# Attention: score matmuls in another order, a result copy one step later, and stacks that come in two halves

### Which function is being tuned?

```python
# layer 0, latent attention                                   # layer 1
scores = einsum('bhsl,bhtl->bhst', q_lat, c) / sqrt(L)         # scores = einsum('bsnh,btnh->bnst', k, q) / sqrt(32)
scores = where(tril, scores, -inf)                             # scores = triu(scores) - 10000 * tril(ones, k=-1)
w = softmax(scores, axis=-1)                                   # attn = softmax(scores, axis=2)
oh = einsum('bhst,bhtd->bhsd', w, v)                           # out = einsum('bnkq,bknh->bqnh', attn, v)
```

### What does the change do?

It has three parts. The five `score1` matmuls of the third pair (`h` = 2) are issued one after each `score2` of that pair instead of after all four, and the wait for the next half-item's stack stands after the first `score2`. The copy of the last half-item's second result moves from behind step 1 to behind step 2 on ScalarE. The stack of an odd half-item (`p` = 1, from `i` = 1) is loaded in two sets of 12 DMAs of 64 KB each: columns 0 to 511 as soon as step 7 of the odd half-item before has been issued by `score2`, columns 512 to 1023 when the whole stack used to start; `score1` waits for the second set ahead of its ninth matmul.

```diff
+            def half(i, c):
+                cols = slice(c * QC, (c + 1) * QC)
+                for r, (x, y) in enumerate(((qh, kh), (qh, kl), (ql, kh))):
+                    for part, to in ((x, qs[1]), (y, ks[1])):
+                        for a in range(HP):
+                            src = part[64 + HD * a:64 + HD * a + HD, cols].bitcast(F32)
+                            sp.dma_start(to[HD * r:HD * r + HD, a, cols].bitcast(F32), src
+                                         ).then_inc(s_st[1] if c else s_st_half, 16)
...
             for i in range(1, NI):
                 for p in range(2):
+                    if p == 1:
+                        sp.wait_ge(s_s2, item_base(i - 1, 1, N_S2) + HP * (STEPS.index((1, 3)) + 1))
+                        half(i, 0)
                     sp.wait_ge(s_s2, item_base(i, p, N_S2) - N_S2)
-                    stack(i, p)
+                    if p == 1:
+                        half(i, 1)
+                    else:
+                        stack(i, p)
...
+            def ahead_score(m, u):
+                if m % 2 and m > 1 and u == len(S1_UNITS[0]):
+                    pe.wait_ge(s_st[1], m // 2 * (16 * DMAS) + 16 * DMAS)
+                score1(m, u)
...
                     for s in (2 * h, 2 * h + 1):
                         for a in range(HP):
                             score2(i, p, s, a)
-                            if ahead and AHEAD[h - 1]:
-                                score1(*ahead.pop(0))
-                    if nxt is not None and AHEAD[h] and not AHEAD[h - 1]:
-                        pe.wait_ge(s_st[nxt[1]], nxt[0] * (16 * DMAS) + 16 * DMAS)
+                            if nxt is not None and AHEAD[h] and not AHEAD[h - 1] and s == 2 * h and a == 0:
+                                if nxt[1] == 0 or nxt[0] == 0:
+                                    pe.wait_ge(s_st[nxt[1]], nxt[0] * (16 * DMAS) + 16 * DMAS)
+                                else:
+                                    pe.wait_ge(s_st_half, nxt[0] * (16 * DMAS))
+                            if ahead:
+                                ahead_score(*ahead.pop(0))
                     for m, u in ahead:
-                        score1(m, u)
+                        ahead_score(m, u)
...
-                    if s == 1 and prev is not None:
+                    if s == 2 and prev is not None:
                         store(*prev, 1)
```

More of the change, by code:

```diff
@@ L801, in attention @@
     PS1, PS2, POD = (psum[0], psum[1], psum[7], psum[6]), psum[2:5], psum[5]
-    s_st = [sem(f"{name}_stack{p}") for p in range(2)]
+    s_st, s_st_half = [sem(f"{name}_stack{p}") for p in range(2)], sem(f"{name}_stack_half")
     s_res, s_inv, s_div, s_ohi, s_olo = ld.s_res, ld.s_inv, ld.s_div, ld.s_ohi, ld.s_olo
```

### Where does the old version spend its time?

How to read it: one execution, slowest core, us unless ns; L and a number is a source line. 1 busy time by engine, 2 the same in 40 slices (tenths; PEclk the granted TensorE clock), 3 DMA queues, 4 the chain that set the end, 5 groups by cost and what they waited for, 6 DMA issues and landing times. The chain is left out here.

```text
span 2087.0 us, 26139 instructions
## 1 busy us (share of the span) xinstructions
PE 1878.1 (90%) x8776; PEld 1319.2 (63%) x8776; DVE 1153.5 (55%) x2604; ACT 789.1 (38%) x1516; POOL 490.8 (24%) x627
## 2 busy tenths in 40 slices
PE   6996999999865999689979999998989999999996
PEld 4564555555645777447855555554758888888885
DVE  5566666666575445294336666664754444444443
ACT  2243666666162455331005666665052112121110
POOL 0002334442512333110002334332501111111110
PEclk8987999999986999899988999999989999999998
DMA  7103334343452566791022434434330000000002
GB/s 285 61 1 78 90 88 118 86 105 94 182 230 87 193 209 213 259 354 36 1 49 54 108 85 98 102 83 126 140 138 1 30 31 31 31 0 30 31 1 81
DMA packets 73053, 209.75 MB, mean 101 GB/s; under 512 B 19168, under 2 KB 19808, under 8 KB 67680
## 3 DMA queue, kind: packets, MB, share of 16 engines
q1 hardware_dynamic: 66688, 187.71, 29.3%
q0 software_dynamic: 6240, 20.45, 2.9%
HBM read 113.48 MB, written 35.65 MB: 71 GB/s over the span
## 5 line engine op out<-in xcount | busy, mean ns | idle before, releaser
L1054 ACT ACTIVATE at_pt<-bank 128x512 f32<-128x512 f32 (+3 forms) x768 | 323.4, 496 | 207.4 <-PE bank L983 206.9
L1090 DVE CUSTOM_DVE_ANT_0 bank<-bank,neg_row 128x128 f32<-128x128 f32 (+3 forms) x512 | 241.8, 514 | 219.5 <-PE bank L948 219.4
L983 PE MATMUL bank<-at_qs,at_ks 128*128 128x512 f32 (+3 forms) x768 | 266.8, 387 | 28.7 <-ACT at_pt L1054 26.1
L973 PE MATMUL bank<-at_pt,at_ve 128*64 128x512 f32 (+3 forms) x1536 | 290.3, 499 | 0.0
L948 PE MATMUL bank<-at_ks,at_qs 96*128 96x512 f32 (+3 forms) x768 | 242.7, 374 | 37.3 <-DMA at_ks<-at_kh 34.4
L983 PEld LDWEIGHTS bank<-at_qs,at_ks 128*128 128x128 f32 x768 | 139.1, 191 | 172.0 <-issue 74.1
L883 POOL TENSOR_SCALAR_AFFINE_SELECT at_pt<-at_pt 128x256 f32<-128x256 f32 x256 | 110.3, 432 | 458.7 <-ACT at_pt L1054 456.9
L1924 PE MATMUL bank<-h_l1b_hi,ffn_whi 128*128 128x512 f32 x512 | 200.1, 391 | 8.1 <-DVE h_l1b_lo L2054 8.1
L1924 PE MATMUL bank<-h_l1b_hi,ffn_wlo 128*128 128x512 f32 x512 | 199.8, 390 | 0.0
L1924 PE MATMUL bank<-h_l1b_lo,ffn_whi 128*128 128x512 f32 x512 | 199.8, 390 | 0.0
L2066 POOL TENSOR_TENSOR ffn_hidlo<-ffn_hid,ffn_hidhi 128x512 fp32r<-128x512 f32 x64 | 82.6, 1290 | 474.7 <-ACT ffn_hidhi L1973 474.7
(11 more groups left out here) (317 smaller groups left out, 3356.2 us busy)
## 6 DMA issues: line engine op xcount, KB each, us to landing
moe_wo<-in_L_ffn_wo SPq DMA_DIRECT2D x39, 512.0 KB, 4.0
at_qs<-at_qh SPq DMA_DIRECT2D x128, 128.0 KB, 2.3
at_ks<-at_kh SPq DMA_DIRECT2D x128, 128.0 KB, 2.4
wmod<-in_L_wmod SPq DMA_DIRECT2D x12, 1024.0 KB, 11.2
at_ks<-at_kl SPq DMA_DIRECT2D x64, 128.0 KB, 2.4
at_qs<-at_ql SPq DMA_DIRECT2D x64, 128.0 KB, 2.3
k_l<-inverse SPq DMA_DIRECT2D x64, 128.0 KB, 2.7
moe_wi<-in_L_ffn_wi SPq DMA_DIRECT2D x8, 1024.0 KB, 7.9
```

The costliest lines, as they stand in the source:

```text
L973: mm = nc.tensor.matmul(POD[64 * a:64 * a + 64, at:QC], ve[p][:, tb, a, :], pt[s % PTS][:, a, at:QC], start=(tb == 0), stop=(tb == 4 * c + 3))
L983: nc.tensor.matmul(PS2[u % 3][:, at:QC], ks[p][:, a, tb * P:(tb + 1) * P], qs[p][:, a, c * QC + at:(c + 1) * QC], start=True, stop=True).t ...
L1054: nc.scalar.activation(pt[s % PTS][:, a, at:QC], PS2[u % 3][:, at:QC], ACT.Exp).then_inc(s_exp, 1)
L1090: nc.vector.tensor_tensor_reduce(out=here, in0=here, in1=t.neg_row[:, QC - n:QC], scale=-1.0, scalar=3e38, op0=ALU.add, op1=ALU.min, accum ...
```

### How long did it take before?

| what | before |
|---|---|
| median of 3 runs | 2088.73 us (2084.09 to 2092.99) |
| the profiled execution: own time, span | 2088.71 us, 2087.0 us |
| PE busy | 1878.1 us, 90% |
| DVE busy | 1153.5 us, 55% |
| ACT busy | 789.1 us, 38% |
| POOL busy | 490.8 us, 24% |
| mean granted TensorE clock | 0.949 |

### What was predicted before the run?

TensorE was taken as the limit, busy 28 to 29 of each 30 us. 16 items at 1.05 us (16.8) plus 14 at 0.1 (1.4) gave 18 us, so 2071 us, 0.9% faster; range 2061 to 2083.

### Did it help?

| what | before | after |
|---|---|---|
| median of 12 runs | 2088.35 us | 2079.49 us |
| lowest to highest | 2084.09 to 2092.99 | 2076.46 to 2084.39 |
| the profiled execution: own time, span | 2088.71, 2087.0 us | 2084.24, 2082.5 us |
| PE busy | 1878.1 us | 1879.8 us |
| mean granted TensorE clock | 0.949 | 0.948 |

What follows compares the result with a forecast made beforehand.

Steps and rivals of the forecast that it cites:

- Spreading the five row scores: Third pair: three of five narrow scores done before the fourth transposed score's start at 320.09, saving about 0.7 us.
- Moving the result copy one step later: Second pair, ScalarE: the 0.48 us wait before the fourth transposed score mostly goes; 0.35 us gained.
- The odd stacks' first halves: Odd stacks' loads: first halves go out some 11 us earlier, second halves needed only in the fourth pair; no stall.
- The even stacks land 0.6 us after the early wait begins: Third pair: whole even stack lands about 319.8, TensorE stalls 0.6 us, ends near 321.2 instead of 321.55; average 0.1 us gained.
- The slower sequence of issues: Even stacks' loads with the last pair of issues at 339.23, landing at 342.25: third pair ends about 0.2 us later.
- The way to the other side: SyncE's queue: twelve more issues per item land stacks 1 us later; 30 items lose 0.5 us, 2104 us; slower by over 0.5%: 0.05.

### Why the forecast came out at twice the gain

The main cause of the measured 8.9 us: in the third pair of attention's half-items, five narrow row scores (128 to 384 columns) now stand between and behind four wide transposed ones. Where the next stack is there in time this shortens the pair from 3.43 to 2.78 us and the half-item from 21.5 to 20.8, 16 times, about 11 us. It needs both the new order and the early halves. With the order changed but the odd stacks loaded whole, the kernel took 2089.5 us, as before the change (ratio 1.0003). With the odd halves kept but the row scores behind the transposed ones again, it took 2083.8, against 2086.2 for the kernel before beside it (ratio 0.9986, no clear difference). The other 14 half-items, whose next stack is even and still comes whole, lose 0.42 us each in the mean (21.73 to 22.15 us in the profiled executions). Below, a half-item is called odd or even after that next one.

The forecast of 18 us failed in two steps. It counted 0.35 us in every odd half-item for the result copy's move, which brought 0.03. And it counted that the even half-items, with their wait moved ahead of three transposed scores, would gain 0.1 us each; they lost. In terms of its sum, the odd ones were to bring 16 x 1.05 = 16.8 us (0.35 in the second pair, 0.7 in the third) and brought 16 x 0.69 = 11.0; the even ones were to bring 14 x 0.1 = 1.4 us and cost 5.9 in the profiled execution. That execution is 4.8 us above the median. In the profiled execution with the copy put back (2077.6 us), which had the same early waits and no fall of the clock behind them, the even half-items cost 2.2 us against before. So the even ones' part of the miss is 3.6 to 7.3 us, the copy's about 5. There is luck in how well 11.0 fits: added up, the odd half-items of the two profiles differ by 11.4 us, but only because a fall of the clock that struck one of them before (2.4 us) happens to cancel the slow start of the second stage after (2.3 us over the first stage's).

Point by point:

- *Spreading the five row scores saves about 0.7 us in the third pair, because three of them are done before ScalarE releases the fourth transposed score.* Right: 0.65. That score still starts 1.25 us into the pair, as before, with three row scores in front of it now and no idle time, where TensorE idled 0.28 us; this moves 0.35 us of row scores out of the tail (320.43 to 320.78 before). The rest of the saving was not in the forecast: in the bunch the fifth row score waited for its bank until VectorE had reduced the first, so it started 0.32 us behind the fourth, and now 0.12. The Trainium skill ("TensorE: Matmul & The Clock Gate", "Step-by-step: what each phase is for") says that TensorE loads the next weights while the present matmul runs. The traces agree for either order: the first row score's weights were loaded from 317.57 after the change and from 320.20 before it, both within the wide matmul ahead of it.
- *Moving the result copy one step later saves 0.35 us in the second pair.* Wrong: 0.03 us, from 3.41 to 3.38, and with the copy put back the kernel was not slower (2077.6 us). I took the whole 0.48 us before the fourth transposed score as held by the copy. But the exponential it waits for started 0.48 us after the pair's first score even with no copy in front of it (314.08 to 314.56, against 0.61 us before), so 0.35 us of waiting stay; and the matmuls with the values then wait for the copy, starting 0.65 us after the transposes' start instead of 0.55. In the sum this term was 16 x 0.35 = 5.6 us for about 0.5 us.
- *The odd stacks' first halves come in time, without a stall.* Right: their 12 issues run from 301.31 to 309.3 and 12 more to 316.9, and no odd half-item of the trace waits for a stack. They go out 8 us earlier in the half-item than the whole stack did, not some 11 as was forecast.
- *The even stacks land 0.6 us after the early wait begins, and the half-items come out 0.1 us faster in the mean.* The direction was wrong. In ten of the fourteen the stall was 0.36 to 0.80 us, near the forecast, but the half-item took 21.55 us in the mean, as before (21.56), where 0.35 us of gain were forecast: the stack landed 1.08 us into the third pair instead of 0.95, and what was left to do took 1.53 us instead of 1.4. (The row at 316.75 from which the landing was forecast is of an odd stack; an even one's, at 295.30, stands at the same place in its half-item.) The slower sequence of issues was counted as 0.2 us lost. It is what the other four had, each with one issue of 1.5 to 2.0 us among its stack's twelve, and they lost 0.05 to 2.6 us. All of their waiting now falls in one stretch (1.35 to 2.08 us), with the three transposed scores, which used to fill a part of it, behind it; and in three of the four the granted clock then fell from 1.00 to 0.50 for some 3 us. With the early wait taken back for the even half-items alone the kernel took 2075.4 us, 4.1 less. The Trainium skill ("TensorE: Matmul & The Clock Gate", "HAM oscillation — how this bites in real kernels") describes such a loop: waits for DMA throttle the array and the next work starts cold. This trace agrees in kind, with 1.00, 0.66, 0.50 and 0.99 in the stretches around the wait; but the waits that the page tells of are about 3 to 5 us long, and the falls here came behind 1.4 to 2.1 us, in the kernel before once behind 0.58 us.
- *The way to the other side: twelve more issues crowd the queue and make all stacks late.* Not what happened to the change, whose even stacks' issues start 5.0 us ahead of the half-item's second pair (329.94 for 334.93), against 4.9 before. It did happen when the even stacks got halves as well: SyncE needs 0.63 us for an issue of 64 or 128 KB, 24 of them in a row ended at 308.8, the second half came 1.2 to 2.9 us late, and the kernel took 2110 us.

That the even half-items lose by their late stacks is shown by the run whose even stacks had eight transfers instead of twelve: 2063.5 us (2086.2 for the kernel before beside it), no wait for a stack left, all such half-items at 20.8 to 21.2 us. Left open is whether the four issues or the four transfers' data made the difference; both end 2.5 us sooner. Open too is why one issue now and then takes 1.1 to 2.2 us instead of 0.6, which it does in the kernel before as well.

### What carries over to other kernels?

Moving a wait forward to interleave more work is a gain only if what is waited for lands before it; for each buffer, set the landing time (last issue plus landing) against the new place of the wait, slow sequences included, and leave the late ones as they were. Where the issuing queue is the limit, as here with 0.63 us for an issue of 64 or of 128 KB, count transfers by their issues, not by their bytes: cutting each in two doubled the queue's time. When an engine waits behind another's copy, check when the thing it needs could have started without the copy; only the difference is to be won (here 0.13 us of 0.48, and most of that went to the next wait).

The Trainium skill ("DMA: Bandwidth & Descriptors", "Issuing engines are not separate DMA queues") has it that issuing from several engines saves only the sequencer's issue time. For the even stacks that is the larger part, 12 x 0.63 = 7.6 us of issues against 2.4 us from an issue to its landing; no run here tried it.

### What did the runs show of the hardware that was not expected?

- The granted clock fell to half behind idle stretches of well under a microsecond: 0.28 and 0.59 us in one half-item (23.88 us long) of the run with the even half-items' wait put back. But it stayed at 1.00 behind one of 1.92 us in the run with the copy put back, whose half-item took 22.95 us. The same sequence can cost 1.5 us more or less for this alone (24.5 us behind a wait of 2.08 us). In the eight traces, apart from the half-items that open the stages, the clock fell in 15 half-items, and each of them had waited for a stack.
- An issue on SyncE takes 0.59 us (0.63 from one to the next) whether it is a stack's of 128 or 64 KB or a result's of 4 KB; those of `k_l<-inverse`, 128 KB too, take 0.42. Some in each trace take 1.1 to 2.2 us. From issue to landing it was 2.0 us (median) for a stack's 64 KB and 2.4 us for 128 KB.
